# The MLP's inner columns of a vision-transformer layer, cut as five chunks of 128 and one of 42, with eps added on VectorE

## The chip, the cores and the metric

The kernel runs on one core of a Trainium2 chip. The metric is device time in microseconds; 776.81 us is the median of three runs of the kernel before. All of it is one hand-scheduled program: every engine has its own instruction stream, and the streams meet in semaphores.

## The reference

What is computed, shortened to what matters (64 sequences of 37 tokens of width 256, so 2,368 rows; all in float32):

```
h = concat(cls, patches @ W + b)                    # 64 x 37 x 256
x = layernorm(h)
xn = ln(x, norm1)                                   # retention with 16 heads
x = x + (silu(xn @ wg + bg) * groupnorm(retain(xn))) @ wo + bo
x2 = ln(x, norm2)
u, g = split(x2 @ w_in + b_in, 2)                   # 682 columns each
h = h + x + (silu(u) * g @ w_out + b_out)
x = layernorm(h)                                    # mixture of experts:
h = h + shared(x) + routed(x)                       # 64 experts, 6 a row, 4 of 8 groups
```

## The kernel before

The program has four parts. First the patches are embedded, 22 tiles of 111 rows. Then retention runs over 11 pairs of such tiles (`stage2`). After that the rows are cut anew by 128: 18 full tiles and one of 64, so ten pairs (`NQ`), of which pair 9 has only the 64 rows. `stages35(s)` runs over these pairs and is written once per engine; it interleaves, in an order written out by hand, the output product of the attention of pair s+1, the MLP of pair s, the norm and routing of pair s-1 and the slots and scatters of pair s-2. At the end come 174 blocks of 128 gathered rows, each through its expert (`gate_up`, `down`), and the sum of the results.

The MLP of a pair works on turned rows, `xT` (128 partitions by 2 halves by 256 columns). Its 682 inner columns are cut into six chunks, `MS` = five of 114 and one of 112. `mlp_in(i, j)` makes gate and up for chunk j on TensorE: for each of the two (`s`) a product over both halves of the contraction (`k`), into two halves of one of three PSUM banks (`bank[j % 3]`), 256 columns each. ScalarE's `hidden(i, j)` puts the Silu of the up half into `su`, VectorE's `hidden(i, j)` adds the gate bias and multiplies, into `hT[:, j, :]`. `mlp_out(i, half_)` then contracts over the chunks, six products for each of the two row tiles; the product of chunk j waits for `hid_ready` of that chunk. The semaphore `mlp_done` goes to VectorE's `mlp_added`.

On VectorE the order within `stages35(s)` is: `mlp_added(s-1)` with the moments of h (L1290, L1252, L1256), `hidden(s, 0)`, `take_slots(s-2)` (it ends with the cast of L1379, which signals `slots_ready`), `gate_heads(s+1)`, `last_norm(s-1)`, `hidden` 1 and 2, `attended(s+1)` with the moments of x, `hidden` 3, `x2_normed(s+1)` (L1269), `choose_groups(s-1)`, `hidden` 4 and 5 (L1284), `choose_experts` and `choice_kept(s-1)`.

GpSimd computes for each norm the factor from the variance (`factors`, L506 addition of eps, L508 power of -0.5) and scatters rows to the slots of their experts, one indirect DMA for each of six choices and row tile (L519). Its order is: factor of h for s-1, five scatters of s-2, factor of x for s+1, the other seven. After the last scatter SyncE may load gathered rows (L414). TensorE fills its wait there with the shared expert's products (`shared_in`), which ScalarE copies (L707, L708); the first transposes of the experts' loop (L1072) wait for both.

Every matmul in the code goes through one of a few helpers, so its line is L763 whatever the stage, and the trace shows each float32 product as two records of a weight load and a stream. ScalarE's queue issues four patch DMAs and then all constants and weights (L555), in an order that a list gives, while SyncE's queue loads patches, the bias rows and the class row.

Of the kernel before, what the change touches and what calls it, by code (L numbers as in the profile page):

```python
# [39 lines left out]
HID, HM, NM = 682, 114, 6  # L40
MS = [HM] * (NM - 1) + [HID - HM * (NM - 1)]
NE, TOPK, NG, TOPG = 64, 6, 8, 4
# [12 lines left out]
EPS = 1e-5  # L55
# [42 lines left out]
def build(nc, a, out):  # L98

    with ExitStack() as ctx:  # L100
# [50 lines left out]
        w_in = carve([128, 2, 2 * HID])  # L151
# [9 lines left out]
        vec = carve([128, NVEC])  # L161
        routing_end = used[0]
# [79 lines left out]
        for name in ("weights", "posrow", "zero_rows", "setup",  # L242
# [6 lines left out]
                     "x2_ready", "x2T_done", "x2T_ready", "in_done", "su_ready", "hid_ready", "mlp_done",  # L249
# [40 lines left out]
        weights += [(wo[:, :, :], a["wo"].rearrange(kpn, p=128)), (w_in[:, :, :], a["w_in"].rearrange(kpn, p=128)),  # L290
# [152 lines left out]
        def _(pool):  # L443
# [6 lines left out]
            for b in range(2):  # L450
                pool.memset(vpad[b][:, :, :, :], 0.0).then_inc(S["prep"], 1)
            pool.memset(spread[:, :, :], 0.0).then_inc(S["prep"], 1)
# [49 lines left out]
            def factors(mv, rstd, i, moments, step, ready):  # L502
                m = tiles(i)
                n, w = m[0][1], len(m)
                pool.wait_ge(S[moments], i + 1)
                pool.tensor_tensor(rstd[0:n, 0, 0:w], mv[0:n, 0:w, 1], eps[0:n, 0:w], ALU.add).then_inc(S[step], 1)  # L506
                pool.wait_ge(S[step], i + 1)
                pool.tensor_tensor(rstd[0:n, 1, 0:w], rstd[0:n, 0, 0:w], half[0:n, 0:w], ALU.pow).then_inc(S[ready], 1)  # L508
# [13 lines left out]
            def stages35(s):  # L522
                if has(s, -1):
                    factors(mv_h, rstd_h, s - 1, "h1_moments", "rs3_step", "rs3_ready")
                if has(s, -2):
                    scatter(s - 2, 0, 0, SPLIT)
                if has(s, 1):
                    factors(mv_x, rstd_x, s + 1, "x1_moments", "rs2_step", "rs2_ready")
# [20 lines left out]
        def _(act):  # L549
            for u in range(2):  # L550
                for c in range(2):
                    act.dma_start(pat[u][:, 3 * c:3 * c + 3, :].rearrange("p k t -> p (k t)"),
                                  a["patches"][u, :, 3 * c * TP:3 * (c + 1) * TP]).then_inc(pat_first[u][c], 16)
            for dst, src in consts + weights:
# [91 lines left out]
            def hidden(i, j):  # L646
                m, c = MS[j], cols(i)
                act.wait_ge(S["in_done"], NM * i + j + 1)
                if i >= 1 or j >= 2:
                    act.wait_ge(S["hid_ready"], NM * i + j - 1)  # L650
                act.activation(su[j % 2][0:m, 0:c], bank[j % 3][0:m, 0:c], ACT.Silu,  # L651
                               bias=col("b_u", j, m)).then_inc(S["su_ready"], 1)
# [108 lines left out]
        def _(pe):  # L761
# [178 lines left out]
            def mlp_in(i, j):  # L940
# [5 lines left out]
                for s in range(2):  # L946
                    for k in range(2):
                        at = s * HID + j * HM
                        ins = mm(bank[j % 3][0:m, s * 256:s * 256 + c], w_in[:, k, at:at + m], xT[:, k, 0:c], k == 0, k == 1)
                ins.then_inc(S["in_done"], 1)  # L950

            def mlp_out(i, half_):
                if half_ == 0 and i >= 1:
                    pe.wait_ge(S["h1_ready"], i)
                for u, n in tiles(i):
                    if u != half_:
                        continue
# [177 lines left out]
        def _(dve):  # L1135
# [112 lines left out]
            def moments(src, st_, mv, p, ready, stats, done):  # L1248
# [8 lines left out]
                ins.then_inc(S[done], 1)  # L1257

            def attended(p):
# [4 lines left out]
                moments(x, st_x, mv_x, p, "x1_ready", "x1_stats", "x1_moments")  # L1264
# [14 lines left out]
            def hidden(i, j):  # L1279
# [4 lines left out]
                dve.scalar_tensor_tensor(hT[0:m, j, 0:c], bank[j % 3][0:m, 256:256 + c], col("b_g", j, m),  # L1284
                                         su[j % 2][0:m, 0:c], ALU.add, ALU.mult).then_inc(S["hid_ready"], 1)

            def mlp_added(q):
# [3 lines left out]
                moments(h, st_h, mv_h, q, "h1_ready", "h1_stats", "h1_moments")  # L1291
# [90 lines left out]
            def stages35(s):  # L1382
                if has(s, -1):
# [213 lines left out]
```

## Time and profile before

| | |
|---|---|
| median of three runs | 776.81 us (776.65 to 776.88) |
| the profiled execution's own time | 778.56 us |
| its span in the trace | 776.7 us |
| granted TensorE clock, mean | 0.982 |
| TensorE busy | 738.2 us, 95% |
| VectorE, GpSimd, ScalarE busy | 411.8, 351.0, 345.5 us |

The span is what the trace covers; the execution's own time contains 1.9 us around it. PE is TensorE's stream of a product and PEld its weight load, which overlap. DVE is VectorE, ACT ScalarE, POOL GpSimd and SP SyncE; a q behind the name stands for the part of the engine that issues DMAs. In a row of a timeline the bracket holds how long the engine had been idle before the instruction and what ended that; "issue" is time for which the trace shows no other engine as the cause.

### The profile page before, as it was taken

The numbers are of one execution on the slowest core, as the hardware profiler recorded it, in microseconds if no ns is written. First come the engines' busy times: TensorE is split into PE (matmuls) and PEld (weight loads), VectorE is DVE, ScalarE is ACT, GpSimd is POOL, SyncE is SP. The second block draws the span as 40 slices with busy tenths as digits, with TensorE's granted clock in tenths as the row PEclk, the third lists the DMA queues.
The fourth block names the chain that finished last, engine by engine and source line by source line (L and its number), as shares of the span: only waits on it lengthen the run. The fifth ranks groups of instructions, "written<-read, shape, count | busy, mean of one in ns | idle before, by whom it ended". The sixth has DMA issues, their size and how long they took to land.

```text
span 776.7 us, 16791 instructions
## 1 busy us (share of the span) xinstructions
PE 738.2 (95%) x5290; PEld 643.0 (83%) x5290; DVE 411.8 (53%) x1506; ACT 345.5 (44%) x862; POOL 351.0 (45%) x415
## 2 busy tenths in 40 slices
PE   5997999999979999999998989999999999999996
PEld 3876888888858888888877779999999999999764
DVE  0334565656544677777764634544444444444486
ACT  0001453534532444444445256666666666666200
POOL 1006521212000177777777726666666656666200
PEclk8999899999979999999999999999999999999998
DMA  5889923232200022222222366576785655553597
GB/s 180 251 242 259 271 77 100 82 93 85 70 1 1 1 83 93 88 88 88 87 89 102 133 214 188 172 238 191 229 255 176 202 165 173 167 174 118 225 416 262
DMA packets 77946, 119.00 MB, mean 153 GB/s; under 512 B 13084, under 2 KB 61221, under 8 KB 77862
## 3 DMA queue, kind: packets, MB, share of 16 engines
q1 hardware_dynamic: 33968, 58.17, 23.3%
q10 hardware_dynamic: 30166, 29.55, 13.4%
q0 software_dynamic: 13728, 30.24, 11.0%
q8 instruction: 42, 0.69, 0.4%
q14 instruction: 42, 0.34, 0.1%
HBM read 126.20 MB, written 54.92 MB: 233 GB/s over the span
## 4 chain that ended last, share of the span: by engine, by line
PE 59%; issue 12%; POOL 11%; DMA 10%; DVE 4%; ACT 2%; SPq 1%; ACTq 1%; POOLq 0%; DVEq 0%
PE bank L763 55%; POOL y_tok L542 10%; DMA W<-y_tok 4%; DMA y_tok<-W 4%; PE bank L1072 1%; PE bank L918 1%; POOL x_slots L519 1%; DMA W<-in_patches 1%; DMA W<-in_b_tok 1%; PE bank L802 1%; DMA W<-in_cls 1%; ACT W L734 0%; DVE W L1536 0%; ACTq L742 0%; SPq L345 0%
## 5 line engine op out<-in xcount | busy, mean ns | idle before, releaser
L763 PE MATMUL bank<-W 128*128 128x128 f32 (+13 forms) x4799 | 713.2, 324 | 23.7 <-DMA W<-y_tok 5.0
L763 PEld LDWEIGHTS bank<-W 128*128 128x128 f32 (+9 forms) x4799 | 602.6, 175 | 112.6 <-issue 22.0
L542 POOL DMA_INDIRECT y_tok<-W x174 | 170.9, 982 | 109.0 <-issue 83.9
L519 POOL DMA_INDIRECT x_slots<-W x114 | 114.7, 1006 | 42.8 <-issue 31.8
L734 ACT ACTIVATE W<-bank,W 128x256 f32<-128x256 f32 x174 | 82.6, 475 | 90.8 <-PE bank L763 71.3
L1485 DVE TENSOR_TENSOR W<-bank,W 128x128 f32<-128x128 f32 x174 | 50.7, 292 | 136.3 <-ACT W L726 135.7
L1072 PE MATMUL bank<-W 128*128 128x128 f32 x348 | 66.4, 273 | 1.8 <-ACT W L708 1.2
L720 ACT ACTIVATE W<-bank 128x256 f32<-128x256 f32 x174 | 66.8, 385 | 1.4 <-PE bank L1072 1.3
L1205 DVE TENSOR_TENSOR W<-bank,W 111x444 f32<-111x444 f32 x88 | 48.3, 611 | 12.0 <-PE bank L763 12.0
L651 ACT ACTIVATE W<-bank,W 114x256 f32<-114x256 f32 (+3 forms) x60 | 27.4, 458 | 60.7 <-PE bank L763 60.6
L497 POOL TENSOR_TENSOR W<-W 111x256 f32<-111x256 f32 x22 | 15.8, 717 | 84.0 <-DVE W L1151 84.0
L726 ACT ACTIVATE W<-bank 128x128 f32<-128x128 f32 x174 | 48.1, 276 | 4.8 <-PE bank L763 4.6
L1072 PEld LDWEIGHTS bank<-W 128*128 128x128 f32 x348 | 43.3, 141 | 2.4 <-issue 1.6
L506 POOL TENSOR_TENSOR W<-W 128x2 f32<-128x2 f32 (+1 forms) x20 | 5.1, 254 | 75.0 <-DVE W L1256 74.9
L1284 DVE SCALAR_TENSOR_TENSOR W<-bank,W 114x256 f32<-114x256 f32 (+3 forms) x60 | 26.9, 461 | 22.4 <-ACT W L651 22.1
L1141 DVE TENSOR_TENSOR W<-bank,W 111x256 f32 x22 | 9.3, 425 | 50.9 <-PE bank L763 35.6
L693 ACT ACT_TABLE_LOAD x1 | 1.3, 1283 | 74.4 <-PE bank L791 74.4
L467 POOL TENSOR_TENSOR W<-W 111x16 f32<-111x16 f32 (+1 forms) x2 | 0.4, 216 | 60.3 <-DVE W L1143 60.3
L572 ACT ACTIVATE W<-bank,W 128x222 f32<-128x222 f32 x44 | 20.0, 536 | 11.7 <-PE bank L763 11.7
L1269 DVE TENSOR_SCALAR W<-W 128x256 f32<-128x256 f32 (+1 forms) x38 | 14.0, 409 | 16.5 <-POOL W L508 16.4
L1210 DVE TENSOR_TENSOR W<-bank,W 111x512 f32<-111x512 f32 x11 | 7.6, 691 | 26.9 <-PE bank L763 26.9
L642 ACT ACTIVATE W<-bank,W 128x256 f32<-128x256 f32 (+1 forms) x20 | 9.9, 545 | 25.4 <-PE bank L918 25.4
(152 smaller groups left out, 489.1 us busy)
## 6 DMA issues: line engine op xcount, KB each, us to landing
W<-in_moe SPq DMA_DIRECT2D x174, 384.0 KB
W<-x_slots ACTq DMA_DIRECT2D x166, 137.0 KB
W<-y_tok SPq DMA_DIRECT2D x18, 768.0 KB, 10.6
x_slots<-W SPq DMA_DIRECT2D x1, 8768.0 KB, 33.7
W<-in_patches SPq DMA_DIRECT2D x20, 333.0 KB, 6.5
y_tok<-W POOLq DMA_INDIRECT x174
x_rows<-W SPq DMA_DIRECT2D x22, 111.0 KB
h_rows<-W SPq DMA_DIRECT2D x22, 111.0 KB
```

What stands on the lines that cost most here:

```text
L519: pool.indirect_dma_start(x_slots, bass.IndirectOffsetOnAxis(ap=slot_i[0:n, t, k:k + 1], axis=0), x[0:n, t, :], None, bounds_check=NE * CA ...
L542: pool.indirect_dma_start(y_tok, bass.IndirectOffsetOnAxis(ap=idx_y[:, b // 2 % EXTRA, b % 2:b % 2 + 1], axis=0), ys[b % YRING], None, bou ...
L572: ins = act.activation(qm[p % 2][:, k, i, :], b[:, k * 2 * TP:(k + 1) * 2 * TP], ACT.Identity, bias=bqm[:, k, i:i + 1], scale=odd[:, i:i + 1])
L651: act.activation(su[j % 2][0:m, 0:c], bank[j % 3][0:m, 0:c], ACT.Silu, bias=col("b_u", j, m)).then_inc(S["su_ready"], 1)
L720: act.activation(xgT[b % 2].rearrange("p a b -> p (a b)"), bank[b % 2][:, 0:256], ACT.Copy).then_inc(S["xgT_ready"], 1)
L726: act.activation(sg[b % 2], bank[2 + b % 2][:, 0:128], ACT.Silu).then_inc(S["sg_ready"], 1)
L734: act.activation(ys[b % YRING], bank[6 + b % 2][:, 0:D], ACT.Copy, scale=dw[:, b // 2 % EXTRA, b % 2, 1:2]).then_inc(S["ys_ready"], 1)
L763: return pe.matmul(out_, lhsT, rhs, start=start, stop=stop)
L1072: ins = pe.transpose(bank[b % 2][:, k * 128:(k + 1) * 128], xg[:, b % RING, k * 128:(k + 1) * 128], ident)
L1205: dve.tensor_tensor(ss[u][:, r, :, :], bank[r][0:TP, 0:4 * TP].rearrange("p (a b) -> p a b", a=4), decay[:, r, :, :], ALU.mult).then_inc(S ...
L1284: dve.scalar_tensor_tensor(hT[0:m, j, 0:c], bank[j % 3][0:m, 256:256 + c], col("b_g", j, m), su[j % 2][0:m, 0:c], ALU.add, ALU.mult).then_ ...
L1485: dve.tensor_tensor(sg[b % 2], bank[2 + b % 2][:, 128:256], sg[b % 2], ALU.mult).then_inc(S["hb_ready"], 1)
```

## The change

`HM` becomes 128, so `MS` is five chunks of 128 and one of 42. The weights of `mlp_in` are laid out anew in SBUF: 640 gate-or-up columns, the other 640, and then one block of 106 columns for the remainders, with one of them in columns 0 to 41, zeros in 42 to 63 and the other in 64 to 105. The last chunk takes one product (over two contraction halves) for both, into 106 partitions of one PSUM half. ScalarE reads partitions 64 and up of it and needs its bias at these partitions (`b_last`). `mlp_out` contracts over 128 partitions for every chunk, the last one too, whose rest is cleared once in `w_out` (GpSimd, at the start) and in `hT` (VectorE, before pair 0). ScalarE's queue waits for the first clearing before it issues constants and weights, and the transfer of w_in is split into four. GpSimd's addition of eps becomes a tensor_scalar on VectorE behind the aggregate, in `moments`.

```diff
-HID, HM, NM = 682, 114, 6
+HID, HM, NM = 682, 128, 6
 MS = [HM] * (NM - 1) + [HID - HM * (NM - 1)]
+MAIN, LAST = HM * (NM - 1), MS[-1]
+UP = 64
...
-        w_in = carve([128, 2, 2 * HID])
+        w_in = carve([128, 2, 2 * MAIN + UP + LAST])
...
+        b_last = carve([128, NM])
...
-(w_in[:, :, :], a["w_in"].rearrange(kpn, p=128)),
+(w_in[:, :, 0:MAIN], a["w_in"][:, 0:MAIN].rearrange(kpn, p=128)),
+(w_in[:, :, MAIN:2 * MAIN], a["w_in"][:, HID:HID + MAIN].rearrange(kpn, p=128)),
+(w_in[:, :, 2 * MAIN:2 * MAIN + LAST], a["w_in"][:, HID + MAIN:2 * HID].rearrange(kpn, p=128)),
+(w_in[:, :, 2 * MAIN + UP:], a["w_in"][:, MAIN:HID].rearrange(kpn, p=128)),
+(b_last[UP:UP + LAST, :], a["c_vec"][0:LAST, VEC["b_u"]:VEC["b_u"] + NM]),
...
             for b in range(2):
                 pool.memset(vpad[b][:, :, :, :], 0.0).then_inc(S["prep"], 1)
+            pool.memset(w_in[:, :, 2 * MAIN + LAST:2 * MAIN + UP], 0.0)
+            pool.memset(w_out[:, NM - 1, :], 0.0).then_inc(S["w_padded"], 1)
...
-            def factors(mv, rstd, i, moments, step, ready):
+            def factors(rstd, i, moments, ready):
                 pool.wait_ge(S[moments], i + 1)
-                pool.tensor_tensor(rstd[0:n, 0, 0:w], mv[0:n, 0:w, 1], eps[0:n, 0:w], ALU.add).then_inc(S[step], 1)
-                pool.wait_ge(S[step], i + 1)
                 pool.tensor_tensor(rstd[0:n, 1, 0:w], rstd[0:n, 0, 0:w], half[0:n, 0:w], ALU.pow).then_inc(S[ready], 1)
...
+            act.wait_ge(S["w_padded"], 1)
             for dst, src in consts + weights:
                 act.dma_start(dst, src).then_inc(S["weights"], 16)
...
-                act.activation(su[j % 2][0:m, 0:c], bank[j % 3][0:m, 0:c], ACT.Silu,
-                               bias=col("b_u", j, m)).then_inc(S["su_ready"], 1)
+                if j < NM - 1:
+                    up, bias = bank[j % 3][0:m, 0:c], col("b_u", j, m)
+                else:
+                    up, bias = bank[j % 3][UP:UP + m, 0:c], b_last[UP:UP + m, NM - 1:NM]
+                act.activation(su[j % 2][0:m, 0:c], up, ACT.Silu, bias=bias).then_inc(S["su_ready"], 1)
...
-                for s in range(2):
+                if j < NM - 1:
+                    for s in range(2):
+                        for k in range(2):
+                            at = s * MAIN + j * HM
+                            ins = mm(bank[j % 3][0:m, s * 256:s * 256 + c], w_in[:, k, at:at + m], xT[:, k, 0:c], k == 0, k == 1)
+                else:
                     for k in range(2):
-                        at = s * HID + j * HM
-                        ins = mm(bank[j % 3][0:m, s * 256:s * 256 + c], w_in[:, k, at:at + m], xT[:, k, 0:c], k == 0, k == 1)
+                        ins = mm(bank[j % 3][0:UP + LAST, 0:c], w_in[:, k, 2 * MAIN:], xT[:, k, 0:c], k == 0, k == 1)
...
-                        ins = mm(bank[3][0:n, u * D:(u + 1) * D], hT[0:m, j, u * 128:u * 128 + n], w_out[0:m, j, :], j == 0, j == NM - 1)
+                        ins = mm(bank[3][0:n, u * D:(u + 1) * D], hT[:, j, u * 128:u * 128 + n], w_out[:, j, :], j == 0, j == NM - 1)
...
                     ins = dve.bn_aggr(mv[0:n, u, :], st_[0:n, u, :])
-                ins.then_inc(S[done], 1)
+                ins.then_inc(S[step], 1)
+                n, w = tiles(p)[0][1], len(tiles(p))
+                dve.wait_ge(S[step], p + 1)
+                dve.tensor_scalar(rstd[0:n, 0, 0:w], mv[0:n, 0:w, 1], EPS, None, ALU.add).then_inc(S[done], 1)
...
-                dve.scalar_tensor_tensor(hT[0:m, j, 0:c], bank[j % 3][0:m, 256:256 + c], col("b_g", j, m),
+                at = 256 if j < NM - 1 else 0
+                dve.scalar_tensor_tensor(hT[0:m, j, 0:c], bank[j % 3][0:m, at:at + c], col("b_g", j, m),
...
+                if s == 0:
+                    dve.memset(hT[:, NM - 1, :], 0.0).then_inc(S["h_padded"], 1)
+                    dve.wait_ge(S["h_padded"], 1)
```

## Rows read from the trace of the kernel before

**Rows 1.** The page: busy time of each engine, share of the span, instructions.

```profile
PE 738.2 (95%) x5290; PEld 643.0 (83%) x5290; DVE 411.8 (53%) x1506; ACT 345.5 (44%) x862; POOL 351.0 (45%) x415
```

**Rows 2.** Stretches (start, end, length, busy us, clock, DMA): one pair in mid-stage.

```profile
core 0: us, PE busy (x) PEld busy (x) DVE busy (x) ACT busy (x) POOL busy (x), PEclk, DMA share, GB/s
305.17:324.45 19.28, 19.28 (x101) 16.35 (x101) 14.05 (x57) 9.24 (x16) 14.06 (x17) 1.00 0.26 89
```

**Rows 3.** The chain that ended last, same pair: start, us, what.

```profile
305.17 9.72 PE bank L763 x48
...
315.33 8.68 PE bank L763 x44
```

**Rows 4.** Timeline of ScalarE, pair 0, chunks 4 and 5: start us, us, instruction.

```profile
242.78 0.47 ACT L651 ACTIVATE W<-bank,W 114x256 f32<-114x256 f32 x1 [1.26 <-PE bank L763]
244.51 0.48 ACT L651 ACTIVATE W<-bank,W 112x256 f32<-112x256 f32 x1 [1.26 <-PE bank L763]
```

**Rows 5.** Groups by shape, 247.5 to 400 us: busy us, mean ns of one.

```profile
L763 PE MATMUL bank<-W 128*114 128x256 f32 x320 | 74.9, 381 | 0.0
L763 PEld LDWEIGHTS bank<-W 128*114 128x114 f32 x320 | 55.2, 178 | 10.6
L763 PE MATMUL bank<-W 114*128 114x256 f32 x160 | 37.3, 378 | 0.0
L763 PEld LDWEIGHTS bank<-W 114*128 114x128 f32 x159 | 29.5, 189 | 4.1
```

**Rows 6.** Timeline of one pair, 307 to 328 us, VectorE, GpSimd, TensorE.

```profile
307.86 0.69 DVE L1290 TENSOR_TENSOR W<-bank,W 128x512 f32<-128x512 f32 x1 [1.08 <-issue]
...
310.13 0.48 DVE L1284 SCALAR_TENSOR_TENSOR W<-bank,W 114x256 f32<-114x256 f32 x1 [0.50 <-ACT W L651]
...
311.23 0.17 DVE L1379 CAST W<-W 128x12 int32<-128x12 f32 x1
...
312.22 1.03 POOL L519 DMA_INDIRECT x_slots<-W  x1 [1.52 <-DVE W L1379]
...
318.38 0.21 POOL L506 TENSOR_TENSOR W<-W 128x2 f32<-128x2 f32 x1
318.67 0.72 POOL L508 TENSOR_TENSOR W<-W 128x2 f32<-128x2 f32 x1
...
319.43 0.73 DVE L1269 TENSOR_SCALAR W<-W 128x256 f32<-128x256 f32 x2 [1.34 <-POOL W L508]
...
321.62 0.88 DVE L1284 SCALAR_TENSOR_TENSOR W<-bank,W 114x256 f32<-114x256 f32 x2
...
323.85 0.60 PE L918 MATMUL bank<-W 128*128 128x128 f32 x4
...
327.14 0.69 DVE L1290 TENSOR_TENSOR W<-bank,W 128x512 f32<-128x512 f32 x1 [1.08 <-issue]
```

**Rows 7.** Timeline of the end of the stage, 405 to 451 us.

```profile
405.39 0.26 DVE L1284 SCALAR_TENSOR_TENSOR W<-bank,W 114x64 f32<-114x64 f32 x1
...
407.25 1.03 POOL L519 DMA_INDIRECT x_slots<-W  x1 [0.69 <-issue]
...
422.37 0.21 POOL L506 TENSOR_TENSOR W<-W 64x1 f32<-64x1 f32 x1
...
447.63 2.22 SPq L414 DMA_DIRECT2D W<-x_slots  x4
...
450.63 0.63 PE L1072 MATMUL bank<-W 128*128 128x128 f32 x4 [1.22 <-ACT W L708]
```

**Rows 8.** Timelines before pair 0; last, ScalarE's DMA queue from 24 to 60 us.

```profile
2.63 0.45 ACTq L555 DMA_DIRECT2D W<-in_c_ident  x1
2.74 0.20 POOL L452 MEMSET W<- 128x128 f32 x1
...
45.44 0.90 PE L763 MATMUL bank<-W 128*111 128x256 f32 x3 [0.80 <-DMA W<-in_patches]
...
224.57 0.55 POOL L506 TENSOR_TENSOR W<-W 128x2 f32<-128x2 f32 x1 [31.66 <-DVE W L1256]
...
q10 hardware_dynamic: 3854, 4.62, 42.8%
```

More of the change, by code:

```diff
@@ L39 @@
 NH, HD = 16, 16
-HID, HM, NM = 682, 114, 6
+HID, HM, NM = 682, 128, 6
 MS = [HM] * (NM - 1) + [HID - HM * (NM - 1)]
+MAIN, LAST = HM * (NM - 1), MS[-1]
+UP = 64
+assert LAST <= UP and UP + LAST <= 128
 NE, TOPK, NG, TOPG = 64, 6, 8, 4
@@ L248, in build @@
                      "x1_stats", "x1_moments", "hx_ready", "rs2_step", "rs2_ready",
-                     "x2_ready", "x2T_done", "x2T_ready", "in_done", "su_ready", "hid_ready", "mlp_done",
+                     "w_padded", "h_padded", "x2_ready", "x2T_done", "x2T_ready", "in_done", "su_ready", "hid_ready", "mlp_done",
                      "h1_ready", "h1_stats", "h1_moments", "rs3_step", "rs3_ready",
@@ L289, in build @@
         weights = [(wqk[:, :, j, :], a[n].rearrange(kpn, p=128)) for j, n in enumerate(("wq", "wk", "wg", "wv"))]
-        weights += [(wo[:, :, :], a["wo"].rearrange(kpn, p=128)), (w_in[:, :, :], a["w_in"].rearrange(kpn, p=128)),
+        weights += [(wo[:, :, :], a["wo"].rearrange(kpn, p=128)), (w_in[:, :, 0:MAIN], a["w_in"][:, 0:MAIN].rearrange(kpn, p=128)),
+                    (w_in[:, :, MAIN:2 * MAIN], a["w_in"][:, HID:HID + MAIN].rearrange(kpn, p=128)),
+                    (w_in[:, :, 2 * MAIN:2 * MAIN + LAST], a["w_in"][:, HID + MAIN:2 * HID].rearrange(kpn, p=128)),
+                    (w_in[:, :, 2 * MAIN + UP:], a["w_in"][:, MAIN:HID].rearrange(kpn, p=128)),
+                    (b_last[UP:UP + LAST, :], a["c_vec"][0:LAST, VEC["b_u"]:VEC["b_u"] + NM]),
                     (w_out[:, 0:NM - 1, :], a["w_out"][0:HM * (NM - 1), :].rearrange(kpn, p=HM)),
@@ L523, in stages35 @@
                 if has(s, -1):
-                    factors(mv_h, rstd_h, s - 1, "h1_moments", "rs3_step", "rs3_ready")
+                    factors(rstd_h, s - 1, "h1_moments", "rs3_ready")
                 if has(s, -2):
@@ L527, in stages35 @@
                 if has(s, 1):
-                    factors(mv_x, rstd_x, s + 1, "x1_moments", "rs2_step", "rs2_ready")
+                    factors(rstd_x, s + 1, "x1_moments", "rs2_ready")
                 if has(s, -2):
@@ L1246, in gate_heads, with moments @@
                                   ALU.mult).then_inc(S["gh_ready"], 1)
-            def moments(src, st_, mv, p, ready, stats, done):
+            def moments(src, st_, mv, rstd, p, ready, stats, step, done):
                 dve.wait_ge(S[ready], p + 1)
@@ L1263, in attended @@
                 dve.tensor_tensor(two(x, p), bank_two(bank[4], p), two(x, p), ALU.add).then_inc(S["x1_ready"], 1)
-                moments(x, st_x, mv_x, p, "x1_ready", "x1_stats", "x1_moments")
+                moments(x, st_x, mv_x, rstd_x, p, "x1_ready", "x1_stats", "rs2_step", "x1_moments")
                 dve.tensor_tensor(two(h, p), two(h, p), two(x, p), ALU.add).then_inc(S["hx_ready"], 1)
@@ L1290, in mlp_added @@
                 dve.tensor_tensor(two(h, q), bank_two(bank[3], q), two(h, q), ALU.add).then_inc(S["h1_ready"], 1)
-                moments(h, st_h, mv_h, q, "h1_ready", "h1_stats", "h1_moments")
+                moments(h, st_h, mv_h, rstd_h, q, "h1_ready", "h1_stats", "rs3_step", "h1_moments")
             def last_norm(q):
```

## The prediction

> **What bounds the kernel now.** I read the busy line first [rows 1]: TensorE is busy for 738.2 of 776.7 us, VectorE for 411.8, GpSimd for 351.0. An average over such different stages does not price an MLP edit, so the next view is the table of stretches [rows 2]. One pair of row tiles in the stage that holds the MLP takes 19.28 us. In it TensorE is busy for all 19.28 us at a granted clock of 1.00 (its upper level, 2.4 GHz), VectorE for 14.05 and GpSimd for 14.06. The chain that ended last [rows 3] shows the same: a pair is one TensorE piece after another. The piece of 9.72 us from 305.17 ends at 314.89, the next of its kind starts at 315.33, and the 0.44 us between are TensorE's transposes; 9.72 + 0.44 + 8.68 + 0.44 make the 19.28. So TensorE's instruction stream sets the pace there and what leaves it comes off the pair, unless a loop through the other engines is nearly as long. The timeline of one pair is for that question.
>
> **Part 1: the short chunk in one product.** Each `mlp_in` chunk is four products of 256 columns (gate and up, two contraction halves). Where nothing else is queued between two chunks, the Silus that wait for them start at 242.78 and 244.51 us [rows 4]: 1.73 us for a chunk, 0.43 us for a product. The chunk of 42 needs two products where the chunk of 112 needed four, which takes 0.865 us out of every pair of 256 rows. The inner width stays at six chunks, so `mlp_out` keeps its twelve products.
>
> How many pairs count? The stage hands over to the routed experts through GpSimd's scatters. In the steady pair GpSimd waits 1.52 us for slots [rows 6]. From 407.25 us on it never waits for slots again, and runs 30 scatters and one norm factor until SyncE may load gathered rows at 447.63 [rows 7]. The expert loop's first transposes, at 450.63, wait for ScalarE's copies of the shared product, and those hang through the routing of pair 9 on its factor at 422.37, inside the same GpSimd chain. So what moves everything behind is the time of `slots_ready(7)`, which follows `mlp_done(8)`. The norm of pair 8 opens pair 9's stretch, so pairs 0 to 8 lie ahead of it, pair 9 does not. The gain is 9 x 0.865 = 7.8 us.
>
> **Part 2: chunks of 128 instead of 114, and the padding.** A product streams 256 columns whatever its height. The weights of `mlp_in` go from 114 to 128 columns, those of `mlp_out` (hT) have 128 columns already. Rows price both [rows 5]: a load of 114 columns takes 178 ns, of 128 columns 189 ns; the products above them take 381 and 378 ns. Loads run under the stream, of which each of a product's two records has 0.216 us, so 11 ns more stay hidden: 0. If they were exposed it would be 40 records x 11 ns = 0.44 us a pair, 4.0 us over nine. The twelve `mlp_out` products contract over 128 partitions now instead of 114 or 112, priced at 0 by the same two rows (381 ns with 128 partitions, 378 ns with 114). The Trainium skill (TensorE: Matmul & The Clock Gate, LDWEIGHTS) has a load last by its columns and not by its contraction depth, at 1.2 columns per ns: an estimate of 107 against 95 ns by that page, a difference of 12 ns, and the trace agrees with its 11.
>
> ScalarE and VectorE work on 42 partitions instead of 112, with the same 256 elements each: 0.
>
> **Part 3: eps moves from GpSimd to VectorE.** Per norm GpSimd loses an addition, 0.21 us plus 0.08 us to the next start (318.38 to 318.67) [rows 6]. VectorE gains an instruction that no row shows. Its bounds are the cast of 128x12 (0.17 us) and one of the two 256-wide tensor_scalars of 319.43 (0.37 us); it is nearest to the cast, and with the wait on its own aggregate I take 0.2 to 0.3 us a norm. Where does it lie? For h, VectorE stands idle 0.50 us ahead of `hidden(0)`, waiting for ScalarE [rows 6], so it is covered. For x it comes before `hidden(3)` and then VectorE waits 1.34 us for GpSimd anyway, so it is covered too; queued behind it is the addition of h and x, which nobody near waits for. If all of it were exposed on the loop below, it would cost 0.3 us a pair.
>
> **Does another loop catch up?** `mlp_done` releases VectorE at 307.86; slots are cast by 311.40; GpSimd starts five scatters at 312.22, does the factor for x at 318.38, and VectorE normalises x2 at 319.43, chooses groups and only then finishes `hidden(4)` and `hidden(5)` at 322.50. TensorE's last `mlp_out` product of the half must start 0.43 us before the transposes of 323.85, at 323.42, and its weight load one record of 0.22 us before that, at 323.20: margin 0.7 us. The change pulls TensorE 0.865 us nearer and GpSimd's missing addition pulls VectorE 0.29 us nearer. Margin left: 0.7 - 0.865 + 0.29, about 0.1 us. That is thin. But the period of this loop is then 14.64 (307.86 to 322.50) - 0.29 + 0.04 (one engine's end to another's start, as from 319.39 to 319.43) + 0.22 + 3.72 (323.42 to the next start at 327.14) = 18.33 us, just under TensorE's 19.28 - 0.865 = 18.42. If GpSimd's 0.29 does not show, the loop takes 18.62 us, a gain of only 0.66 us a pair. GpSimd's own work is at most 19.28 - 1.52 of waits - 0.58 saved = 17.2 us, not a bound.
>
> **The ends of the stage.** Ahead of pair 0 the factor stands in the open: TensorE waits for GpSimd's addition (0.55 us here) and power [rows 8]. An addition of 0.2 us on VectorE in its place gives 0.3 us, between 0 and 0.4. The memset of hT lies in VectorE's wait for `hidden(0)` of pair 0. At pair 9 the additional VectorE step is not covered, since `hidden(9, 0)` starts there at 405.39 without a wait: 0.3 us later for slots 7. It is given back by the missing addition at 422.37 on GpSimd [rows 7]: 0.
>
> **The start.** ScalarE now holds its first constant until GpSimd has cleared the padding. Its first constant went out at 2.63 us; GpSimd reaches the place of the new memsets at 2.74 and needs 0.20 us for 128 columns [rows 8]; 44 and 256 columns more are 0.5 us, so about 0.6 us of delay. Nothing needs these constants until the embedding is done, and the first patches are issued ahead of the wait. They do share the DMA engines with the bias and class rows on which the embedding waits, in our favour if in any. w_in becomes four transfers and b_last is a fifth: 1,024 + 42 pieces of rows instead of 256, so 810 more. ScalarE's queue moved 3,854 packets in 42.8% of 16 engines x 36 us [rows 8], 64 ns each; 810 x 64 / 16 = 3.2 us of all engines at most, 0 at least if only bytes count. It is spent under the embedding, of which ten tiles of 12 records (2.6 us each at 0.216 us) are still to come when TensorE has its one wait for patches, 0.80 us at 45.44. What the pieces can delay are such patches. Rows of 2,560 bytes instead of 5,456 may even shorten it. I take 0, between -0.8 and +1.6 (that wait gone, or two more like it). The Trainium skill (DMA: Bandwidth & Descriptors, Specifications) wants 512 bytes or more in a transfer for full rate, and two of the new ones have 168 in a piece; no row of this trace shows that price, and the sum does without it.
>
> **The sum.** -7.8 (products) -0.3 (first factor) + 0 (tail) + 0 (start) = -8.1 us. The profiled execution took 778.56 us with a span of 776.7, 1.75 us above the median of 776.81; 778.56 - 8.1 = 770.5 for a profile like it, and for the median 776.81 - 8.1 = 768.7 us.
>
> **The rivals.**
> - The loop through VectorE and GpSimd becomes the bound (18.62 us a pair or a little more). For it: a margin of 0.1 us. Against: it needs GpSimd's saving to vanish. 8 pairs x 0.21 = 1.7 us lost: 770.4 us, and up to 771.5 if VectorE's 0.3 us is in it as well. Chance 0.13.
> - Patches come late. For it: DMA engines are full in this stretch and one wait is there already. Two waits of 0.8 us more give 770.3. Chance 0.10. The Trainium skill's rule on 512 bytes (DMA: Bandwidth & Descriptors, Specifications) speaks for this rival; the trace neither bears it out nor excludes it.
> - Padding is not free: 11 ns a record exposed, 4.0 us: 772.7. Against: the 128-column loads of hT already stand in a gapless stream. Chance 0.03.
> - Slower than before. The mechanism would be the embedding: a tile of patches is issued when its buffer comes free, three tiles of 2.6 us ahead of its use. If all ten tiles loaded beside the weights came 0.8 us late, the 8.1 us would be gone; more than 0.8 us each makes the kernel slower, about 778. Against: only one of them waits now. Chance 0.04.
> - No change, since the cut lies off the path: the chain of waits excludes it for eight pairs. Chance 0.01.
>
> The forecast itself has 0.69. Its own range is 767.3 to 769.8; the first two rivals stretch it to 771.6, and a patch wait that disappears to 767.0. A difference under 0.2% (1.6 us) can't be told from none. Faster 0.94, same 0.02, slower 0.04.
>
> **What would show it.** The pair in the middle of the stage takes 18.4 us, with TensorE busy throughout; the Silu of chunk 5 starts 0.87 us after that of chunk 4 in pair 0; no wait of TensorE for VectorE's `hidden` line; GpSimd's wait for slots stays above 0.9 us; the rows of the experts are loaded near 439.5 instead of 447.63; at most one patch wait. A pair above 18.5 us, or a start of TensorE's later stage that moves by less than 7 us, makes me wrong.

## The result, and the profile after

| | before | after |
|---|---|---|
| median | 776.85 us (776.36 to 779.32, 6 runs) | 770.13 us (767.05 to 771.35, 6 runs) |
| ratio after to before | | 0.9897, 95% interval 0.9875 to 0.9919 |
| profiled execution, its span | 778.56, 776.7 us | 768.00, 766.1 us |

Faster by 1.0%; 768.7 us was forecast, and the measured median lies 1.4 us above it. With the experiments the kernel before ran 63 times more (mean 778.3 us, 774.7 to 782.0) and the changed one 12 times more (all 18: mean 769.9). On the means of one chip at a time (this table first, then the two repetitions below) the change is worth -7.8, -7.6 and -8.2 us. The medians of the table alone are 6.7 us apart. So the gain of 8.1 was sized well as a sum by the means, while the base of 776.81, three runs, lies 0.7 to 2.1 us under the means of the same kernel on those other chips (777.5, 778.6, 778.9). As will be seen, the sum came out through terms that were not all mine.

The busy line of the changed kernel's page, which answers to [rows 1]: busy us, share of the span, instructions.

```profile
PE 731.9 (96%) x5250; PEld 643.0 (84%) x5250; DVE 419.3 (55%) x1527; ACT 345.1 (45%) x862; POOL 349.7 (46%) x397
```

TensorE has 40 records fewer, which are two products of two records in each of ten pairs. VectorE has 21 instructions more (20 additions and a memset), GpSimd 18 fewer (20 additions fewer, two memsets more).

One pair in mid-stage of the changed kernel, for [rows 2] (stretch, length, busy us, clock, DMA), and its pieces in the chain that ended last, for [rows 3] (start, us, what):

```profile
298.82:317.26 18.44, 18.44 (x99) 16.06 (x97) 14.72 (x60) 9.24 (x16) 13.79 (x15) 1.00 0.25 92
```

```profile
298.82 0.44 PE bank L930 x4
299.26 9.73 PE bank L775 x48
309.00 0.44 PE bank L930 x4
309.43 7.83 PE bank L775 x40
317.26 0.44 PE bank L930 x4
```

The pair went from 19.28 to 18.44 us. The piece with chunks 4 and 5 lost four of its 44 records and 0.85 us, and everything else stands: 0.44 + 9.73 + 0.44 + 7.83. TensorE is still busy for all of it.

The Silus of the last two chunks of pair 0, for [rows 4] (timeline, ScalarE):

```profile
239.92 0.47 ACT L664 ACTIVATE W<-bank,W 128x256 f32<-128x256 f32 x1 [1.26 <-PE bank L775]
240.78 0.47 ACT L664 ACTIVATE W<-bank,W 42x256 f32<-42x256 f32 x1 [0.39 <-PE bank L775]
```

They start 0.86 us apart (0.87 forecast) where two full chunks lie 1.73 apart.

GpSimd and VectorE in the steady pair, for [rows 6] (timeline; the bracket holds the idle time before and what ended it):

```profile
305.33 0.17 DVE L1399 CAST W<-W 128x12 int32<-128x12 f32 x1
...
306.32 1.03 POOL L527 DMA_INDIRECT x_slots<-W  x1 [1.33 <-DVE W L1399]
...
310.62 0.25 DVE L1272 BATCH_NORM_AGGREGATE W<-W 128x2 f32<-128x6 f32 x2
310.90 0.27 DVE L1276 TENSOR_SCALAR W<-W 128x2 f32<-128x2 f32 x1
...
312.51 0.75 POOL L516 TENSOR_TENSOR W<-W 128x2 f32<-128x2 f32 x1
...
313.30 0.80 DVE L1288 TENSOR_SCALAR W<-W 128x256 f32<-128x256 f32 x2 [1.10 <-POOL W L516]
```

The new instruction (L1276) takes 0.27 us. GpSimd waits 1.33 us for slots (more than 0.9 was asked), then goes from the fifth scatter to the power with nothing between them. VectorE still waits 1.10 us for that power: its addition was covered. The one for h takes longer, 0.42 us in this pair (at 303.76), and is just covered too: from `mlp_added` to the cast of the slots it is 3.37 us in both kernels (307.86 to 311.23, 301.96 to 305.33).

But the loop is as near as forecast. In one pair of this trace TensorE's weight load waits 0.49 us on VectorE's `hidden` (L1304); in that pair GpSimd's first scatter took 1.30 us, not the 1.03 of the pair above, and began 0.15 us later in the pair. (One more pair has a wait of 0.10 us.)

```profile
269.23 1.30 POOL L527 DMA_INDIRECT x_slots<-W  x1 [1.77 <-DVE W L1399]
...
279.25 0.73 PEld L775 LDWEIGHTS bank<-W 128*128 128x128 f32 x4 [0.49 <-DVE W L1304]
```

What was not forecast begins at pair 9. TensorE's first transposes there, and its granted clock in stretches of 2 us (length, busy, clock, DMA):

```profile
397.46 1.11 PE L930 MATMUL bank<-W 128*128 128x128 f32 x4 [1.18 <-DVE W L1288]
```

```profile
394.00:396.00 2.00, 2.00 (x23) 1.00 0.28 105
396.00:398.00 2.00, 0.82 (x6) 0.81 0.20 74
398.00:400.00 2.00, 2.00 (x12) 0.50 0.19 70
...
404.00:406.00 2.00, 2.00 (x7) 0.50 0.37 140
406.00:408.00 2.00, 2.00 (x7) 0.63 0.25 92
408.00:410.00 2.00, 2.00 (x13) 1.00 0.32 118
```

TensorE waits 1.18 us for VectorE to normalise h of pair 8, which `turn_xf(8)` transposes. The clock then stands at 0.50 (1.2 GHz, the lower of its two levels) until about 407, where the trace of before has 1.00 from 392 to 440 although its wait at this place is as long (1.27 us, at 407.38). The handover rows, for [rows 7]:

```profile
438.87 2.22 SPq L422 DMA_DIRECT2D W<-x_slots  x4
...
442.85 0.63 PE L1088 MATMUL bank<-W 128*128 128x128 f32 x4 [1.22 <-issue]
```

SyncE loads gathered rows at 438.87 instead of 447.63 (439.5 forecast), and the experts' transposes start at 442.85 instead of 450.63, 7.8 us earlier. As the next paragraph shows, 2.15 us of both come from a stage that the change leaves alone.

**Where the 10.6 us between the two traces lie.** I mark both traces at the same instructions. Start to the end of the embedding: 72.88 to 72.07, so -0.8. Retention, to the first transposes of the MLP's stage: 153.85 to 151.70, so -2.15. That one is chance: over the fourteen traces of this study the stretch lasts either 151.7 to 151.9 or 153.9 to 154.3 us, in both kinds of kernel, and between 215 and 220 us the clock was 0.66 in the trace of before and 1.00 in this one. (The retention stage is not touched by the change.) Pair 0: -0.8. The eight pairs behind it: 156.80 to 150.42, so -6.4. From there to the slot rows: 43.92 to 45.27, so +1.35. The experts' loop: 279.54 to 279.03, -0.5. The last stage, in which `y_tok` is summed: 49.53 to 48.20, -1.3.

### The profile page after: what moved, and what is told of

Read it like the earlier page. It is cut to its first block, busy times and chain, and to the rows that moved or that the text cites. A ratio compares the mean times of both kernels' runs of the same rounds, so it can differ in the third digit from the quotient of the medians.

```text
span 766.1 us, 16719 instructions
## 1 busy us (share of the span) xinstructions
PE 731.9 (96%) x5250; PEld 643.0 (84%) x5250; DVE 419.3 (55%) x1527; ACT 345.1 (45%) x862; POOL 349.7 (46%) x397
## 4 chain that ended last, share of the span: by engine, by line
PE 81%; DVE 5%; DMA 5%; issue 4%; POOL 3%; ACT 1%; SPq 0%; ACTq 0%; DVEq 0%; POOLq 0%
PE bank L775 74%; PE bank L1088 4%; DMA W<-y_tok 3%; POOL y_tok L550 2%; PE bank L930 1%; DMA W<-in_b_tok 1%; PE bank L814 1%; DMA W<-in_cls 1%; DMA y_tok<-W 1%; DVE W L1559 1%; DVE W L1554 0%; DVE W L1552 0%; POOL x_slots L527 0%; DVE W L1556 0%; POOL W L516 0%
## 5 line engine op out<-in xcount | busy, mean ns | idle before, releaser
L775 PE MATMUL bank<-W 128*128 128x128 f32 (+9 forms) x4759 | 707.3, 324 | 21.5 <-DVE W L1157 4.6
L775 PEld LDWEIGHTS bank<-W 128*128 128x128 f32 (+5 forms) x4759 | 602.0, 176 | 104.6 <-issue 23.7
L664 ACT ACTIVATE W<-bank,W 128x256 f32<-128x256 f32 (+3 forms) x60 | 27.4, 456 | 57.5 <-PE bank L775 56.6
L516 POOL TENSOR_TENSOR W<-W 128x2 f32<-128x2 f32 (+1 forms) x20 | 15.4, 769 | 71.7 <-DVE W L1276 71.1
L1304 DVE SCALAR_TENSOR_TENSOR W<-bank,W 128x256 f32<-128x256 f32 (+3 forms) x60 | 27.0, 462 | 17.7 <-ACT W L664 16.8
L581 ACT ACTIVATE W<-bank,W 128x222 f32<-128x222 f32 x44 | 20.0, 535 | 11.5 <-PE bank L775 11.5
L572 ACT ACTIVATE W<-bank,W 128x222 f32<-128x222 f32 x22 | 10.6, 533 | 22.5 <-PE bank L814 22.5
## 6 DMA issues: line engine op xcount, KB each, us to landing
W<-y_tok SPq DMA_DIRECT2D x18, 768.0 KB, 10.6
```

The costliest lines, as they stand in the source:

```text
L581: ins = act.activation(qm[p % 2][:, k, i, :], b[:, k * 2 * TP:(k + 1) * 2 * TP], ACT.Identity, bias=bqm[:, k, i:i + 1], scale=odd[:, i:i + 1])
L664: act.activation(su[j % 2][0:m, 0:c], up, ACT.Silu, bias=bias).then_inc(S["su_ready"], 1)
L775: return pe.matmul(out_, lhsT, rhs, start=start, stop=stop)
L1304: dve.scalar_tensor_tensor(hT[0:m, j, 0:c], bank[j % 3][0:m, at:at + c], col("b_g", j, m), su[j % 2][0:m, 0:c], ALU.add, ALU.mult).then_in ...
```

## Experiments

Each kernel is compared with runs of the kernel before on its own chip; "the stretch of eight pairs" runs from the transposes of pair 0 to the addition of `mlp_added(8)`, "the tail" from there to the first transposes of the experts.

### The changed kernel again, 5 rounds

No edit.

> The changed kernel as it is, for the spread of its time and the granted clock of each run. Theory A (the 1.4 us between forecast and median are low-clock time that a run has or has not): the runs lie on a line of span against mean clock, before and after alike, and a run at the clock 0.982 of the kernel before takes about 768. Theory B (the loop through VectorE and GpSimd costs it in every run): no such line, all runs near 770.

Measured: 770.04 us median (767.77 to 772.24, 6 runs), ratio 0.9898 [0.987, 0.9926]. The stretch of eight pairs took 150.36 us and the tail 49.32 (49.25 in the first trace, 46.92 before). So the result repeats, and the late tail with it. The clock of a run goes with its time: over the 18 runs of this kernel the mean clock lies between 0.975 and 0.984 and correlates with the span at -0.87; at 0.982 a run took 768.0 to 769.4 us. Between two levels of 1.0 and 0.5 a mean of 0.979 stands for 2 x 0.021 x 768 = 32 us at the lower one. The 63 runs of before have a mean of 0.983 and 26 us.

### The products alone, eps left on GpSimd

```diff
-            def factors(rstd, i, moments, ready):
+            def factors(mv, rstd, i, moments, step, ready):
...
+                pool.tensor_tensor(rstd[0:n, 0, 0:w], mv[0:n, 0:w, 1], eps[0:n, 0:w], ALU.add).then_inc(S[step], 1)
+                pool.wait_ge(S[step], i + 1)
...
-                dve.tensor_scalar(rstd[0:n, 0, 0:w], mv[0:n, 0:w, 1], EPS, None, ALU.add).then_inc(S[done], 1)
+                ins.then_inc(S[done], 1)
```

> The new chunks and the single product for both remainders, with eps added on GpSimd as before. If the saved addition on GpSimd is what keeps the loop through VectorE short, a pair in mid-stage takes about 18.6 us and TensorE waits for the hidden line, so 1.5 to 2 us more than the changed kernel (771 to 772). If the loop has more room than I worked out, the pair takes 18.42 us as in the changed kernel and the time is within 0.5 us of it.

Measured: 769.69 us (769.41 to 770.6, 6 runs), ratio 0.9896 [0.9873, 0.9919]. TensorE's weight loads in its timeline, one pair apart:

```profile
299.81 0.73 PEld L777 LDWEIGHTS bank<-W 128*128 128x128 f32 x4 [0.27 <-DVE W L1303]
318.44 0.73 PEld L777 LDWEIGHTS bank<-W 128*128 128x128 f32 x4 [0.33 <-DVE W L1303]
```

The loop is the bound here: every pair waits, a pair takes 18.57 to 18.63 us (18.62 by my sum for this loop), and the stretch of eight pairs 151.60 against 150.42. So moving the addition to VectorE is worth 1.2 us in that stage. In the total, where 1.5 to 2 us were expected, it is worth nothing that can be seen: mean 769.8 against 769.9 of the changed kernel on the same chip. This kernel's mean clock is 0.982, some 27 us at the lower level instead of 31, and its tail is 48.45 us at a clock of 0.93. What the shorter stage gains, the clock took back; that the one follows from the other isn't shown.

### Eps alone

```diff
-                pool.tensor_tensor(rstd[0:n, 0, 0:w], mv[0:n, 0:w, 1], eps[0:n, 0:w], ALU.add).then_inc(S[step], 1)
-                pool.wait_ge(S[step], i + 1)
...
-                ins.then_inc(S[done], 1)
+                ins.then_inc(S[step], 1)
+                n, w = tiles(p)[0][1], len(tiles(p))
+                dve.wait_ge(S[step], p + 1)
+                dve.tensor_scalar(rstd[0:n, 0, 0:w], mv[0:n, 0:w, 1], EPS, None, ALU.add).then_inc(S[done], 1)
```

> The kernel before, with eps added on VectorE and nothing else changed. By my prediction TensorE's stream sets the pair, so a pair stays at 19.28 us and the time stays within 0.5 us of before; the rival that eps on VectorE is worth something alone would show 1 us or more.

Measured: 777.11 us (773.59 to 782.38, 12 runs), ratio 0.9994 [0.9973, 1.0014]. The pieces of its chain are those of [rows 3]:

```profile
305.89 9.72 PE bank L761 x48
315.61 0.44 PE bank L916 x4
316.05 8.68 PE bank L761 x44
```

Eps by itself is worth nothing, in the pair (19.28 us) as in the total. Its trace has the clock of 0.89 in the tail too (49.54 us), without any product removed.

### The new layout with four products for the last chunk

```diff
-                    for k in range(2):
-                        ins = mm(bank[j % 3][0:UP + LAST, 0:c], w_in[:, k, 2 * MAIN:], xT[:, k, 0:c], k == 0, k == 1)
+                    for s in range(2):
+                        for k in range(2):
+                            ins = mm(bank[j % 3][0:UP + LAST, s * 256:s * 256 + c], w_in[:, k, 2 * MAIN:], xT[:, k, 0:c], k == 0, k == 1)
```

The two added products repeat the block into the half that nobody reads.

> The changed kernel, with the products of the last chunk made twice (into both halves of the bank; the second half is not read): four products again, all padding, layout and transfers as in the changed kernel. If the two products that went are the whole gain, the pair is back at 19.28 us and the time within 0.5 us of before (776 to 777.5). If the padded height or the new start cost or give something, it differs by that.

Measured: 776.3 us (772.83 to 780.76, 12 runs), ratio 0.9983 [0.9961, 1.0005]. Its chain and its group of loads for the last chunk:

```profile
302.99 8.43 PE bank L775 x42
311.42 0.44 PE bank L930 x4
311.86 8.70 PE bank L775 x44
320.56 0.44 PE bank L930 x4
```

```profile
L775 PEld LDWEIGHTS bank<-W 128*106 128x106 f32 x80 | 13.2, 171 | 3.1
```

With four products the gain is gone: 8.70 us for 44 records, 8.68 in the kernel before. What all the padding costs is the stretch of eight pairs, 156.98 against 156.80: 0.02 us a pair. The rival in which padding isn't free is out. The mean lies 1.35 us below that of before, which the interval can't tell from zero; its embedding is shorter, as told with the start, below.

### Four scatters ahead of the factor instead of five

```diff
-SPLIT = 5
+SPLIT = 4
```

(On the changed kernel. `SPLIT` is the number of scatters that GpSimd issues before x's factor.)

> The changed kernel with GpSimd's factor for x behind four scatters instead of five, which brings it 1.28 us earlier in each pair. If the loop through VectorE and GpSimd holds the pair at its edge in the changed kernel, eight pairs lose their last waits: 150.0 us or a little less from the transposes of pair 0 to the addition of pair 8, against 150.4. In the time that is half a microsecond at most. If TensorE's stream alone sets the pair, nothing moves.

Measured on a second chip: 769.58 us (765.15 to 771.13, 6 runs), ratio 0.986 [0.9832, 0.9888]. No weight load waits on `hidden` any more, and the stretch of eight pairs takes 150.06 us. That closes the sum of the stage: 156.80 + 0.18 (padding) - 8 x 0.865 = 150.06. The changed kernel's 150.42 has 0.36 more, its one wait of 0.49 with some slack.

### A delay on VectorE, in both kernels

```diff
+        scratch = carve([128, D])
...
+                    dve.tensor_scalar(scratch[:, :], w_in[:, 0, 0:D], 1.0, None, ALU.mult)
```

It stands ahead of `hidden(s, 4)`, once in the kernel before, once in the changed one.

> The kernel before with one needless instruction of VectorE over 256 columns (0.4 us) ahead of the last two hidden chunks of each pair. My margin there was 0.7 us, so a pair stays at 19.28 us and the time stays within 1 us of before. If TensorE waits, the margin was smaller than I worked out.

> The changed kernel with the same needless instruction of 0.4 us. With a margin of about 0.1 us, at least 0.3 us of it shows in each pair: 18.75 us or more instead of 18.44, TensorE waits for the hidden line in each, and the time rises by 2.5 to 3.5 us. If the pair stays at 18.44 us the loop has more room than I worked out.

Measured: in the kernel before 779.56 us (777.69 to 782.16, 10 runs), ratio 1.001 [0.9987, 1.0033]. Seven of the eight pairs stay at 19.28, and TensorE waits in one, whose first scatter took 1.39 us:

```profile
285.20 0.73 PEld L764 LDWEIGHTS bank<-W 114*128 114x128 f32 x4 [0.96 <-DVE W L1285]
```

The stretch of eight pairs takes 157.61 us instead of 156.80. In the changed kernel the time is 770.7 us (767.48 to 772.11, 4 runs), ratio 0.9881 [0.9846, 0.9916], with this in TensorE's timeline:

```profile
299.11 0.73 PEld L776 LDWEIGHTS bank<-W 128*128 128x128 f32 x4 [0.33 <-DVE W L1305]
317.75 0.73 PEld L776 LDWEIGHTS bank<-W 128*128 128x128 f32 x4 [0.33 <-DVE W L1305]
```

The pair is 317.75 - 299.11 = 18.64 us, 0.20 more than without the delay. The instruction puts off the next start by 0.25 us, and 0.25 - 0.20 = 0.05 us is what is left of the loop's margin in a steady pair; my forecast was 0.1. The expected 18.75 us came from a delay of 0.4 us. In the kernel before the same delay is free in a steady pair, while in the pair with the slow scatter it used up the margin of 0.7 us and more. The total did not rise by the 2.5 to 3.5 us that were expected: the stretch of eight pairs is 151.95 us, 1.5 more, and the ratio is that of the changed kernel (0.9887 to 0.9898) within its interval.

### The wait at pair 9 filled

```diff
+                if s == NQ - 1:
+                    shared_in(0)
                 if has(s, -1):
                     turn_xf(s - 1)
```

The wait is TensorE's at pair 9, ahead of `turn_xf(8)` (L930). A block of the shared expert's products is taken from the later fill and put there; the other blocks move up by one place each.

> The changed kernel with the shared expert's product of pair 0 moved ahead of the transposes of pair 8 in pair 9's stretch, where TensorE waited 1.2 us for VectorE and the granted clock fell to its lower level for ten us behind it, and the later shared products each one place earlier. If the wait is what brings the lower clock there, the clock stays at 1.00 from 390 to 440 us, the first transposes of the experts' loop start 2 us earlier, and the mean clock of the runs rises to 0.984 or more; time about 768. If the lower clock comes whatever stands in that place, the mean clock stays near 0.980 and the time near 770.

Measured: 769.17 us (767.31 to 770.26, 6 runs), ratio 0.9863 [0.984, 0.9887]. TensorE at that place, the window of the tail, and the experts' first transposes:

```profile
394.75 4.90 PE L775 MATMUL bank<-W 128*128 128x64 f32 x27
399.49 0.60 PE L930 MATMUL bank<-W 128*128 128x128 f32 x4
```

```profile
393.00:440.00 47.00, 40.45 (x225) 33.67 (x223) 24.59 (x116) 17.61 (x32) 32.52 (x35) 1.00 0.34 113
```

```profile
439.83 0.41 PE L1090 MATMUL bank<-W 128*128 128x128 f32 x2 [3.03 <-DMA W<-x_slots]
```

No wait at that place, a clock of 1.00, and a tail of 46.36 us: the transposes start 3.0 us before those of the changed kernel. The six runs have a mean clock of 0.984, where the changed kernel has 0.979. Yet its span is 767.3. TensorE now waits 3.03 us for the gathered rows, which are loaded at 437.52 instead of 438.87, and 1.2 us more for such rows behind its first transposes. From that load to the first load of `y_tok` it takes 281.0 us, the changed kernel 279.0 to 280.3 in its three traces, so that at `y_tok` nothing of the earlier start is left (718.55 against 717.90). The start of the experts' loop is thus paced by the rows of the slots and not by TensorE. That the whole loop is, two traces with the wait filled don't show: eps alone has 281.0 us there as well.

### Both: the wait filled and four scatters first

Both edits above, on a third chip, beside the changed kernel once more.

> The changed kernel with both edits that the experiments point to: the factor for x behind four scatters, and the shared product of pair 0 moved into TensorE's wait at pair 9. No wait for the hidden line, clock 1.00 from 390 to 440 us. If the two gains add up and are not taken back in the experts' loop, 1 to 2 us under the changed kernel on the same chip; if the loop is paced by its own transfers, within 0.5 us of it.

> The changed kernel once more, on the chip of these runs, for comparison. Mean over runs 7.5 to 8.5 us under before. The lower granted clock stands between 390 and 415 us in its trace, as in the two traces of it so far, if it belongs to the changed stage; it is gone if it comes by chance.

Measured: both edits 769.71 us (765.63 to 770.49, 6 runs), ratio 0.9871 [0.9841, 0.99], mean 768.96; the changed kernel 770.35 us (768.78 to 772.38, 6 runs), ratio 0.9887 [0.9861, 0.9913], mean 770.33. Each has its tail as before: 46.39 us at a clock of 1.00, and 49.24 with this row:

```profile
390.00:440.00 50.00, 46.48 (x231) 38.68 (x230) 29.98 (x149) 17.76 (x33) 37.38 (x39) 0.90 0.32 107
```

The combination is 1.4 us ahead by the means, with overlapping runs. It is the best that was tried and is not shown to be faster.

### The start alone, in the kernel before

All of the new start (the split transfer, `b_last`, two memsets, one of them over `b_last` instead of the gap in `w_in`, and ScalarE's wait), and then the same without memsets and wait:

```diff
-        ... (w_in[:, :, :], a["w_in"].rearrange(kpn, p=128)),
+        ... (w_in[:, :, 0:640], a["w_in"][:, 0:640].rearrange(kpn, p=128)),
+                    (w_in[:, :, 640:682], a["w_in"][:, 640:682].rearrange(kpn, p=128)),
+                    (w_in[:, :, 682:1322], a["w_in"][:, 682:1322].rearrange(kpn, p=128)),
+                    (w_in[:, :, 1322:1364], a["w_in"][:, 1322:1364].rearrange(kpn, p=128)),
+                    (b_last[64:106, :], a["c_vec"][0:42, VEC["b_u"]:VEC["b_u"] + NM]),
...
+            pool.memset(b_last[:, :], 0.0)
+            pool.memset(w_out[:, NM - 1, :], 0.0).then_inc(S["w_padded"], 1)
...
+            act.wait_ge(S["w_padded"], 1)
```

> The kernel before with the start of the changed one and nothing else: two memsets, ScalarE's wait for them, w_in in four transfers of 640 and 42 columns twice, and b_last. My prediction took 0 for this. The traces so far have an unbroken chain of 240 TensorE records through the embedding in every kernel with the new start and a wait for patches in every kernel with the old one. If the start does that, the chain is unbroken here too, the embedding is 1 to 2 us shorter and the time 1 to 2 us under before. If it was chance, a patch wait stands in the trace and the time is that of before.

> As the start alone, but without the memsets and without ScalarE's wait: only w_in in four transfers, and b_last. If the patch wait goes because rows of w_in of 2,560 bytes share the DMA engines with the patches more evenly than rows of 5,456, it is gone here too, with the same 1 to 2 us. If it goes because ScalarE's queue starts 0.5 us later, it stands here.

Why it was asked. In the changed kernel the embedding's products are one unbroken group, where the kernel before has its wait for patches [rows 8]:

```profile
16.23 54.76 PE L775 MATMUL bank<-W 128*111 128x256 f32 x240 [4.56 <-DVE W L1157]
```

Measured: start alone 778.27 us (775.02 to 781.72, 12 runs), ratio 0.9989 [0.9969, 1.001]; pieces alone 778.07 us (774.66 to 783.09, 12 runs), ratio 0.9995 [0.9972, 1.0018]. Both still wait for patches, first row the start alone, second the pieces alone:

```profile
32.84 39.23 PE L771 MATMUL bank<-W 128*111 128x256 f32 x180 [0.56 <-DMA W<-in_patches]
```

```profile
47.36 23.60 PE L768 MATMUL bank<-W 128*111 128x256 f32 x108 [0.16 <-DMA W<-in_patches]
```

So the new pieces, those of the remainders with only 42 x 4 = 168 bytes each, cost nothing that 12 runs can tell, and neither they nor ScalarE's wait take the patch wait away. The theory that the new start shortens the embedding fell. The shortening itself stands: from the first bias addition to the reduction behind the embedding it is 55.3 to 56.6 us (mean 56.0) in the nine traces with the full new layout, four products or two, and none of them waits for patches behind 16 us; it is 56.5 to 58.3 (mean 57.4) in the five others, and all of them wait. What all nine have besides is `w_out` in chunks of 128 partitions instead of 114, and other addresses in SBUF. Neither was tried alone; the cause stays open. (The two groups nearly touch: the shortest of the five, 56.55 us, lies below the longest of the nine, 56.63.)

## Why the prediction came out right, and which of its terms did not

**Part 1, the products: right in place and price.** A chunk with two products takes 0.86 us less, four products give it all back, and the mid-stage pair is 18.44 us (18.42 forecast). The eight pairs gained 6.4 instead of 6.9 us: 0.18 went to the padding and 0.36 to a wait in the loop. Pair 0 gained 0.8.

**Part 2, height and width: 0 forecast, 0.02 us a pair measured.** A load of 106 columns takes 171 ns beside 178 and 189 for 114 and 128 [rows 5], all of them under the stream.

**Part 3, eps.** 0.27 us on VectorE for x, covered, as said. Over the twenty of the trace it takes 0.15 to 0.45 us, and six of them, all for h, went over my 0.3 (0.42 to 0.45); they stayed covered. Without GpSimd's saving the loop is the bound at 18.6 us a pair, as worked out.

**The rival of the loop: real as a margin, not as a loss of 1.7 us.** What is left is 0.05 us (0.1 forecast). Its first sign of trouble is a pair like the one at 279.25, so the forecast sign "no wait of TensorE for VectorE's `hidden` line" failed in two pairs. Where the loop does become the bound, with the addition left on GpSimd, it costs 1.2 us in the stage. (The rival's upper bound doesn't follow from its own terms: 8 x (0.21 + 0.3) = 4.1 us would give 772.8, not 771.5. The measured median shows neither loss.)

**The first factor: the step that missed its price.** I took 0.3 us off because GpSimd's first addition took 0.55 us [rows 8], where that of the steady pair takes 0.21. Now the power stands at that place, and takes the extra time over:

```profile
221.87 1.08 POOL L516 TENSOR_TENSOR W<-W 128x2 f32<-128x2 f32 x1 [30.11 <-DVE W L1276]
```

1.08 us for a power that took 0.71. The rest of the path is the addition on VectorE, and from the start of the aggregate to the end of the power it is 1.65 us before and 1.61 after: 0 instead of -0.3.

**The tail: 0 forecast, and too simple.** I priced instructions there and not the clock. All three traces of the changed kernel have 0.89 to 0.90 in the tail, before 1.00; slot rows come 1.1 to 1.35 us later against `mlp_added(8)`, TensorE's first transposes 2.3. GpSimd's chain, the one that I had followed, is not what came late: the cast for slots 7 comes 0.25 us later (0.3 forecast), GpSimd makes it up as forecast, and its last scatter ends 42.2 us behind `mlp_added(8)`, 42.3 before. What came late is that scatter's landing, for which SyncE waits. Its load of slot rows follows the scatter's end by 1.59 us before and by 2.67 to 3.04 in the three traces of the changed kernel. First the kernel before, then the changed one:

```profile
441.42 0.97 SPq L408 DMA_DIRECT2D W<-in_moe  x2
445.13 0.91 POOL L519 DMA_INDIRECT x_slots<-W  x1 [0.30 <-issue]
447.63 2.22 SPq L414 DMA_DIRECT2D W<-x_slots  x4
```

```profile
433.64 0.97 SPq L416 DMA_DIRECT2D W<-in_moe  x2
434.92 0.91 POOL L527 DMA_INDIRECT x_slots<-W  x1 [0.30 <-issue]
438.87 2.22 SPq L422 DMA_DIRECT2D W<-x_slots  x4
```

The first two transfers of expert weights (`in_moe`) are issued 4.6 us ahead of the last scatter's end in the one and 2.2 in the other, so they lie nearer to the scatters. Over the fourteen traces this goes with the delay: 1.59 us in the four with 4.6 us, 1.74 to 2.33 in the five with 3.4, 2.67 to 3.04 in the five with 2.2. That the one causes the other was not tried. The four are those with a clock of 1.00 in the tail and the wait unfilled; the five with 2.2 have 0.89. The lower clock would then cost by what it does to TensorE's work ahead of these transfers, and the wait at pair 9 is likely part of it, since filling it kept the clock at 1.00 in both kernels that did so. It isn't the whole cause: two of the five traces with the old products (eps alone, and the delay in the kernel before) have a low clock there too, 0.89 and 0.93 between 403 and 450 us, while the other three have 1.00 behind the same wait.

**The start: 0 forecast, -1.4 us by the traces.** My bounds were -0.8 (for the wait that disappears) and +1.6, so it lies outside them. ScalarE's constants went out 0.5 us later (3.15 instead of 2.63), 0.6 forecast, and 880 packets more are on its queue, 810 forecast.

**The last stage: not looked at, -1.2 us by the traces.** From the first load of `y_tok` to the end it takes 48.2 to 48.8 us in the eight traces with two products and 49.5 to 50.5 in the six with four. The changed kernel, then the one with four products, each at its last two tiles:

```profile
756.51 2.14 PE L775 MATMUL bank<-W 128*128 128x256 f32 x8 [0.17 <-DMA W<-y_tok]
759.46 2.28 PE L775 MATMUL bank<-W 128*128 128x256 f32 x8 [0.81 <-DMA W<-y_tok]
```

```profile
762.06 2.14 PE L775 MATMUL bank<-W 128*128 128x256 f32 x8 [0.19 <-DMA W<-y_tok]
766.18 2.18 PE L775 MATMUL bank<-W 128*128 128x256 f32 x8 [1.97 <-DMA W<-y_tok]
```

The last transfer lands about 1 us sooner. The DMA engines are full in this stage in both (a share of 1.0), and no row says why one order of transfers ends better than the other. It stays open.

**The sum again.** Products -7.2 (0.8 + 6.4), tail +1.2, embedding -1.4, last stage -1.2, first factor 0: -8.6 us beside the measured -7.6 to -8.2. My -8.1 is close because +1.2, +0.5 and +0.3 of what I had missed stand against -2.6 of what I had missed the other way. The median lies 1.4 us over the forecast, about as much as the base lay under the mean of its 63 later runs (1.5 us).

One of my signs held by luck. I had said that a start of TensorE's later stage that moves by less than 7 us makes me wrong. It moved by 7.8 us in the first trace, of which 2.15 are the retention stage and 0.8 the embedding. In the other two traces of the changed kernel it stands at 444.32 and 445.75, 6.3 and 4.9 us before 450.63: what the stage gained, the tail partly took.

## What to carry to other kernels

Where TensorE has no gap, count records: what an edit saves is the number of products it removes, by the duration of one, and the height and the width of a tile up to 128 cost next to nothing. Then work out the period of the second-longest loop in the same stage, to a tenth of a microsecond, and expect a wait in the pair whose scatter is late. Behind the stage ask what paces the next one: there the gathered rows did and not TensorE, so 3 us of earlier start bought almost nothing. And follow a chain of transfers to their landing, not to the last instruction that issues one. And take the base from many runs: three that agree within 0.3 us came from a kernel whose runs spread over 7 us.

## What the runs showed of the hardware that was not expected

At some places of GpSimd's program the first instruction of a norm factor takes some 0.35 us more, whichever it is: 0.55 us for an addition that else takes 0.21 [rows 6], 1.08 for a power that else takes 0.70 to 0.76. Work that is moved off the first instruction leaves that part behind. It isn't the length of the rest that decides: in every trace it stands behind rests of some 31, 15 and 6 us, and not behind those of 9 and 11 us between them (0.19 and 0.70 us); what does stays open.

A float32 weight load went with its columns: 171, 178 and 189 ns for 106, 114 and 128. The Trainium skill (TensorE: Matmul & The Clock Gate, LDWEIGHTS) has the same slope at 1.2 columns per ns (an estimate of 18 ns from 106 to 128 columns by that page), and the trace agrees with its 18.

The share of time at TensorE's lower clock differs between executions of one program, from 0.974 to 0.989 in the mean clock of the kernel before, and with it the time by several microseconds. A stage can be 1.2 us shorter in every trace and the total unmoved, as with the products alone.
